# Retention with q and k turned by TensorE instead of by a DMA, and the three projection biases added by a matmul in PSUM

**Trace summary.** One profiled execution on the slowest core, in us unless ns is written; L12 is line 12 of the kernel. 1 busy time (PEld: TensorE's weight loads), 2 busy tenths in 40 slices (PEclk: granted clock), 3 DMA queues, 4 the chain that ended last, 5 costly groups with the idle time before them and its releaser, 6 DMA issues. The chain is left out here.

```text
span 1359.8 us, 21563 instructions
## 1 busy us (share of the span) xinstructions
PE 1232.0 (91%) x7438; PEld 653.3 (48%) x7438; DVE 964.6 (71%) x2041; ACT 675.4 (50%) x1410; POOL 227.6 (17%) x351
## 2 busy tenths in 40 slices
PE   7889999999999969689899999746479999999998
PEld 3434444444444424244344444323256666666664
DVE  6588777777779747667689578667688666666667
ACT  4565544454545433434345462223356766676662
POOL 2222222222121111112122100011081000000023
PEclk9999999999999979889899999877789999999999
DMA  6286888666665484955846432330186766567664
GB/s 249 63 208 171 212 215 207 171 156 148 155 148 141 116 132 117 124 109 135 133 119 172 101 86 55 47 63 16 40 301 226 262 224 228 202 234 255 224 209 132
DMA packets 200553, 214.36 MB, mean 158 GB/s; under 512 B 161527, under 2 KB 162039, under 8 KB 191520
## 3 DMA queue, kind: packets, MB, share of 16 engines
q1 hardware_dynamic: 174160, 125.52, 36.1%
q0 software_dynamic: 26320, 87.91, 22.4%
HBM read 162.72 MB, written 14.16 MB: 130 GB/s over the span
## 5 line engine op out<-in xcount | busy, mean ns | idle before, releaser
L72 PE MATMUL bank<-arena_sb 128*128 128x512 f16 (+1 forms) x1840 | 638.6, 348 | 15.7 <-DVE arena_sb L811 5.9
L73 PE MATMUL bank<-arena_sb 128*128 128x512 f16 (+1 forms) x1840 | 637.8, 347 | 0.0
L74 PE MATMUL bank<-arena_sb 128*128 128x512 f16 (+1 forms) x1840 | 637.5, 347 | 0.0
L72 PEld LDWEIGHTS bank<-arena_sb 128*128 128x128 f16 x1840 | 180.7, 98 | 180.9 <-issue 14.3
L74 PEld LDWEIGHTS bank<-arena_sb 128*128 128x128 f16 x1840 | 180.9, 98 | 159.4 <-issue 4.5
L73 PEld LDWEIGHTS bank<-arena_sb 128*128 128x128 f16 x1840 | 180.8, 98 | 157.8 <-issue 3.6
L759 ACT ACTIVATE arena_sb<-arena_sb 128x1 f32<-128x1 f32 x128 | 26.0, 203 | 376.2 <-DVE arena_sb L1205 376.2
L1871 DVE SCALAR_TENSOR_TENSOR arena_sb<-arena_sb 128x512 f16<-128x512 f32 x256 | 158.0, 685 | 15.5 <-ACT arena_sb L1730 8.9
L469 POOL DMA_DIRECT2D arena_sb<-ctx_t x128 | 68.9, 539 | 592.2 <-DVE arena_sb L811 576.5
L1170 DVE SCALAR_TENSOR_TENSOR XN_sb<-XN_sb,arena_sb,bank 128x512 f32<-128x512 f32 x128 | 95.4, 745 | 76.8 <-PE bank L74 75.8
L1197 DVE TENSOR_REDUCE arena_sb<-bank 128x1 f32<-128x512 f32 x128 | 87.7, 685 | 57.3 <-PE bank L74 57.3
(11 more groups left out here) (224 smaller groups left out, 1233.0 us busy)
## 6 DMA issues: line engine op xcount, KB each, us to landing
arena_sb<-fc SPq DMA_DIRECT2D x64, 1024.0 KB, 5.1
arena_sb<-ctx_t POOLq DMA_DIRECT2D x128, 256.0 KB, 4.0
arena_sb<-ctx_n POOLq DMA_DIRECT2D x128, 256.0 KB, 4.2
arena_sb<-w POOLq DMA_DIRECT2D x5, 1024.0 KB, 8.3
disp<-arena_sb SPq DMA_DIRECT2D x16, 256.0 KB, 4.8
arena_sb<-disp SPq DMA_DIRECT2D x7, 512.0 KB, 5.7
expert_out<-arena_sb SPq DMA_DIRECT2D x7, 512.0 KB, 3.3
arena_sb<-arena_sb SPq DMA_TRANSPOSE x144, 3.1
```

The costliest lines, as they stand in the source:

```text
L72: pe.matmul(out, left_hi, right_hi, start=first, stop=False)
L73: pe.matmul(out, left_hi, right_lo, start=False, stop=False)
L74: return pe.matmul(out, left_lo, right_hi, start=False, stop=last)
```

**Old kernel.**

| what | value |
|---|---|
| median of 3 runs | 1366.88 us (1364.44 to 1368.5) |
| the profiled execution | 1361.57 us, span 1359.8 us |
| TensorE matmul (PE) busy | 1232.0 us, 91% of the span |
| VectorE (DVE) busy | 964.6 us, 71% |
| ScalarE (ACT) busy | 675.4 us, 50% |
| mean granted TensorE clock | 0.952 of full speed |
| DMA transposes | 144 (128 of the cross attention, 16 of the retention), median 3.1 us from issue to landing |

**Computes.**

```python
x = x + _L0_xattn_ref(_layernorm(x), ctx_1024, W, b)        # 2 x 8192 context rows
x = x + _L0_attn_ref(_layernorm(x), Wq, bq, Wk, bk, Wv, bv, Wg, bg, Wo, bo, gn_w, gn_b)
x = x + _L0_ffn_ref(_layernorm(x), gate_w, fc1_w, fc1_b, fc2_w, fc2_b)
...
# inside _L0_attn_ref, 16 heads of 32
q = _heads(x @ Wq + bq)
k = _heads(x @ Wk + bk)
v = _heads(x @ Wv + bv)
q, k = _rotary_xpos(q, k)                 # xm * (cos * s) + _rotate_half(xm) * (sin * s)
mask = _decay_mask(S)                     # gamma ** (i - j), causal, normalised by row
scores = jnp.einsum('bhqd,bhkd->bhqk', q, k) * mask[None]
ret = jnp.einsum('bhqk,bhkd->bhqd', scores, v)
ret = (ret - mean) / jnp.sqrt(var + GN_EPS) * gn_w + gn_b   # mean and var of each head
return silu(x @ Wg + bg) * concat(ret) @ Wo + bo
```

**Patch.** The DMA transposes of q and k are gone from the retention. TensorE transposes q and k as float32 tiles through the identity into the PSUM banks of their projections (`turn`, 8 transposes for a tile of 128 tokens); ScalarE and VectorE read those banks and write the high and the low part of the turned tensors. The low and high part of k in its natural layout, which the state needs, are made apart (`kn_high`, `kn_low`), for three tiles of four. The biases are no longer added by VectorE: each projection begins with one more matmul whose contraction has two rows, constant weights of -64 and two float16 rows that together hold the bias, and the rotation and the split of v read PSUM with the scale folded in. The steps are renumbered to 17 slots for a tile, the loads of the rotation tables are spread one by one, and the steps of the gate, the group norm and the output projection move one unit earlier. The core of the diff:

```diff
-    STEPS = 18
+    STEPS = 17
...
+    minus = arena.take([P], F16)
+    bias_q = arena.take([D], F16)
...
-    flat = [{h: two.take([2 * D], F16) for h in HALVES}, {h: four.take([2 * D], F16) for h in HALVES}]
+    natural = [two.take([2 * D], F16), four.take([2 * D], F16)]
+    turned_q = [two.take([D]), four.take([D])]
...
+    over_bias = over(at_bias)
+    rounded = over(at_grown).take([D], F16)
+    bias_2 = {"q": bias_q, "k": over_bias.take([D], F16), "v": over_bias.take([D], F16)}
...
-            def step(i, r):
-
-                b = before(i)
-                if r in (5, 6):
-                    h = HALVES[r - 5]
-                    sp.wait_ge(sem[f"{h}_lo"], i + 1)
-                    if i == 0:
-                        sp.wait_ge(sem["score"], HALF)
-                    if i == 5:
-                        sp.wait_ge(sem["av"], UNITS)
-                    if b is not None:
-                        sp.wait_ge(sem["pv"], b + 1)
-                    sp.dma_start_transpose(turned_t[place(i)][h], flat[place(i)][h])\
-                        .then_inc(sem[f"{h}_t{i % 2}"], 16)
...
+            pool.memset(minus, -W_SCALE).then_inc(sem["minus"], 1)
...
-                act.wait_ge(sem[f"{h}_turn"], i + 1)
-                b = before(i)
+                z, b = place(i), before(i)
+                act.wait_ge(sem[f"{h}_tp"], i + 1)
                 if i == 0:
                     act.wait_ge(sem["score"], HALF)
                 if i == 5:
                     act.wait_ge(sem["av"], UNITS)
                 if b is not None:
-                    act.wait_ge(sem[f"{h}_t{b % 2}"], 16 * (b // 2 + 1))
-                    if h == "k" and b % QT < LAST:
-                        act.wait_ge(sem["growth"], states(b) + 1)
-                act.activation(flat[place(i)][h][:, 0:D], work[place(i)][:, 2 + HALVES.index(h), :], ACT.Copy)\
+                    act.wait_ge(sem["pv"], b + 1)
+                act.activation(turned_t[z][h][:, 0:GROUPS, :], tp[BANKS[z][HALVES.index(h)]][:, :, :], ACT.Copy)\
                    .then_inc(sem[f"{h}_hi"], 1)
 
+            def kn_high(i):
+
+                act.wait_ge(sem["k_turn"], i + 1)
+                if i == 5:
+                    act.wait_ge(sem["av"], UNITS)
+                if before(i) is not None:
+                    wait(act, sem["growth"], states(before(i) + 1))
+                act.activation(natural[place(i)][:, 0:D], work[place(i)][:, 3, :], ACT.Copy)\
+                   .then_inc(sem["kn_hi"], 1)
...
-                act.wait_ge(sem["v_b"], i + 1)
+                act.wait_ge(sem["qkv"], 3 * i + 3)
                 if i == 5:
                     act.wait_ge(sem["av"], UNITS)
                 if before(i) is not None:
                     act.wait_ge(sem["pv"], before(i) + 1)
-                act.activation(v[place(i)][:, 0, :], work[place(i)][:, 0, :], ACT.Copy).then_inc(sem["v_hi"], 1)
+                act.activation(v[place(i)][:, 0, :], bank[BANKS[place(i)][2]][:, :], ACT.Copy,
+                               scale=1 / W_SCALE).then_inc(sem["v_hi"], 1)
...
+                if n in (59, 60, 61):
+                    if n == 59:
+                        act.wait_ge(sem["bias_in"], 16)
+                    wait(act, sem["bias_2"], n - 59)
+                    act.activation(rounded, bias[:, n - 59, :], ACT.Copy).then_inc(sem["rounded"], 1)
...
-            def biases(i, h):
+                return turned_q[place(i)] if h == "q" else work[place(i)][:, 3, :]
+
+            def ready(i, h):
+
+                z = place(i)
+                dve.wait_ge(sem["qkv"], 3 * i + "qkv".index(h) + 1)
+                dve.wait_ge(sem[f"table_in{z}"], 64 * loads(i))
+                if i == 4:
+                    dve.wait_ge(sem["gated"], GROUPS)
+                if i == 5:
+                    dve.wait_ge(sem["score"], UNITS)
+
+            def cosine(i, h):
                 z, b = place(i), before(i)
-                if i == 0 and h == "q":
-                    dve.wait_ge(sem["bias_in"], 16)
-                    dve.wait_ge(sem["w_lo"], KD * N_W)
-                dve.wait_ge(sem["qkv"], 3 * i + "qkv".index(h) + 1)
-                if h == "q":
-                    if i == 4:
-                        dve.wait_ge(sem["gated"], GROUPS)
-                    if i == 5:
-                        dve.wait_ge(sem["score"], UNITS)
-                    if b is not None:
+                if b is not None:
+                    if h == "q":
+                        dve.wait_ge(sem["q_tp"], b + 1)
+                    else:
                         dve.wait_ge(sem["s_lo"], GH * (b + 1))
-                else:
-                    last = "q" if h == "k" else "k"
-                    dve.wait_ge(sem[f"{last}_swap"], 2 * (i + 1))
-                    dve.wait_ge(sem[f"{last}_cos"], i + 1)
-                dve.scalar_tensor_tensor(out=work[z][:, 0, :], in0=bank[BANKS[z]["qkv".index(h)]][:, :],
-                                         scalar=1 / W_SCALE, in1=bias[:, "qkv".index(h), :],
-                                         op0=ALU.mult, op1=ALU.add).then_inc(sem[f"{h}_b"], 1)
-
-            def cosine(i, h):
-                z = place(i)
-                if h == "q":
-                    dve.wait_ge(sem[f"table_in{z}"], 64 * loads(i))
-                dve.wait_ge(sem[f"{h}_b"], i + 1)
-                dve.tensor_tensor(row(i, h), work[z][:, 0, :], table[z][:, 2 * HALVES.index(h), :], ALU.mult)\
-                   .then_inc(sem[f"{h}_cos"], 1)
+                dve.scalar_tensor_tensor(out=row(i, h), in0=bank[BANKS[z]["qkv".index(h)]][:, :],
+                                         scalar=1 / W_SCALE, in1=table[z][:, 2 * HALVES.index(h), :],
+                                         op0=ALU.mult, op1=ALU.mult).then_inc(sem[f"{h}_cos"], 1)
 
             def swap(i, h):
-                z = place(i)
-                dve.wait_ge(sem[f"{h}_b"], i + 1)
+                z, b = place(i), before(i)
                 if h == "k":
                     dve.wait_ge(sem["q_turn"], i + 1)
-                a, b, c = (pairs(r) for r in (work[z][:, 1, :], work[z][:, 0, :],
+                elif b is not None:
+                    dve.wait_ge(sem["s_lo"], GH * b + 2)
+                a, b, c = (pairs(r) for r in (work[z][:, 1, :], bank[BANKS[z]["qkv".index(h)]][:, :],
                                               table[z][:, 2 * HALVES.index(h) + 1, :]))
                 for o in range(2):
-                    dve.tensor_tensor(a[:, :, o], b[:, :, 1 - o], c[:, :, o], ALU.mult)\
+                    dve.scalar_tensor_tensor(out=a[:, :, o], in0=b[:, :, 1 - o], scalar=1 / W_SCALE,
+                                             in1=c[:, :, o], op0=ALU.mult, op1=ALU.mult)\
                        .then_inc(sem[f"{h}_swap"], 1)
 
             def turn(i, h):
@@ -951,14 +957,21 @@
                    .then_inc(sem[f"{h}_turn"], 1)
 
             def low(i, h):
-                f = flat[place(i)][h]
+                z = place(i)
                 dve.wait_ge(sem[f"{h}_hi"], i + 1)
-                dve.tensor_tensor(f[:, D:2 * D], row(i, h), f[:, 0:D], ALU.subtract).then_inc(sem[f"{h}_lo"], 1)
+                dve.tensor_tensor(turned_t[z][h][:, GROUPS:2 * GROUPS, :], tp[BANKS[z][HALVES.index(h)]][:, :, :],
+                                  turned_t[z][h][:, 0:GROUPS, :], ALU.subtract).then_inc(sem[f"{h}_lo"], 1)
+
+            def kn_low(i):
+                f = natural[place(i)]
+                dve.wait_ge(sem["kn_hi"], states(i) + 1)
+                dve.tensor_tensor(f[:, D:2 * D], row(i, "k"), f[:, 0:D], ALU.subtract).then_inc(sem["kn_lo"], 1)
 
             def v_low(i):
                 z = place(i)
                 dve.wait_ge(sem["v_hi"], i + 1)
-                dve.tensor_tensor(v[z][:, 1, :], work[z][:, 0, :], v[z][:, 0, :], ALU.subtract)\
+                dve.scalar_tensor_tensor(out=v[z][:, 1, :], in0=bank[BANKS[z][2]][:, :], scalar=1 / W_SCALE,
+                                         in1=v[z][:, 0, :], op0=ALU.mult, op1=ALU.subtract)\
                    .then_inc(sem["v_lo"], 1)
 
...
-                if r in (1, 3):
-                    h = HALVES[r // 2]
-                    biases(i, h)
+                if r in (1, 2):
+                    h = HALVES[r - 1]
+                    ready(i, h)
                     cosine(i, h)
-                if r in (2, 4):
-                    h = HALVES[r // 2 - 1]
                     swap(i, h)
                     turn(i, h)
+                if r == 4:
+                    low(i, "q")
+                    if i % QT < LAST:
+                        kn_low(i)
                 if r == 5:
-                    biases(i, "v")
-                    low(i, "q")
-                if r == 6:
                     low(i, "k")
-                if r == 7:
                     v_low(i)
-                if r in (8, 9):
-                    mask(i, 2 * (r - 8))
-                if r in (10, 11):
-                    s_low(i, 2 * (r - 10))
+                if r in (7, 8):
```

(185 more changed lines are left out.)

3 lines of the change are left out of this document (2 added, 1 removed).

**Effect.** The kernel now needs 3.9% less time.

The changed kernel takes 1313.32 us (median of 4 runs, 1311.33 to 1315.33) against 1366.27 us for the kernel before (median of 4 runs): a ratio of 0.9612 with a 95% interval of 0.959 to 0.9634. The profiled execution has a span of 1312.1 us, and the mean granted clock rose from 0.952 to 0.972.

The account below looks back on a forecast made before the run. The prediction took TensorE to bound both places where the change acts. Savings of 33 (early wait), 19 (late wait) and 8 us (clock), less 12 us of new work, made 48 us less: 1319 us, range 1298 to 1347 us.

Parts of the forecast that it names:

- That TensorE bounds both places and stands idle ahead of the scores: Cross attention and late retention: TensorE is the bound, idle ahead of the score matmuls 37.8 us early, 31.3 us late.
- 33 of wait: Four early tiles: nearly all of TensorE's wait ahead of the score matmuls vanishes, 33 of 37.8 us.
- 8 of clock: Stretch at 500 to 620 us, clock 0.89 against 0.99 before: part of the loss comes back, about 8 us.
- 12 of new work: TensorE's added work: 16 groups of four float32 transposes cost 7 us, 24 bias matmuls 5 us.
- before the retention joins: Cross attention ahead of the retention: TensorE busy 385.70 of 400 us, so whatever stops it adds to the time.
- That TensorE's turn takes the wait away: Retention: short steps over TensorE, ScalarE, VectorE replace DMA transposes; 33 of 37.8 us go early, some 19 of 31.3 late.
- That the wait is the price of turning q and k by DMA: Retention scores: the late 31.3 us was put down to the DMA transposes, the early 37.8 us read as the same.
- 13 us forecast: Late retention: some 19 of 31.3 us of wait go, less about 6 us of new work.
- The step "24 bias matmuls at 0.22 us": Projections on TensorE: the added bias matmuls cost 0.22 us each, 5 us for all 24.
- The rival of round trips over three engines: At 16 turns of q and k TensorE waits 3 us each, 48 us: about 1372 us; chance of slower 0.04.

**Why the time was right and the reason only in part.**

**The main cause.** In the kernel before, two things fell together: the DMA transposes of q and k of a tile, which TensorE needs one unit of the cross attention later, and a burst of four loads of 256 KB for the rotation tables, issued within 1.6 us. At 470 to 500 us the share of the DMA engines was 1.04, against 0.74 at 100 to 300 us; the transposes of that stretch took 14.4 us to land (median) instead of 3.1, and TensorE, in order, waited 12.5 us ahead of the score matmuls (37.8 us over the four early tiles). The change takes both away, as it turns q and k on TensorE and spreads the loads, and either is enough to close the early holes. With the loads spread and nothing else changed the kernel took 1310.3 us against 1364.5. With the whole change but the early loads issued in bursts again it took 1315.8. With the whole change but q and k turned by DMA again it took 1315.8 as well. The changed kernel itself took 1313.3. And with nothing changed but the start of the early bursts, three units later, it took 1318.4.

**That TensorE bounds both places and stands idle ahead of the scores: right early, not late.** TensorE was busy 200 of 200 us at 100 to 300 us, and the 37.8 us of early waits went to 4.7 with the loads spread and to nothing listed in the changed kernel. The cross attention ended 29.7 us earlier, for 35 us forecast (33 of wait and 8 of clock, less half of the 12 of new work). In the late retention TensorE was busy only 57.7 of 94.0 us: there the chain of steps sets the time. The prediction's window for the cross attention "before the retention joins", 100 to 500 us with 385.70 us busy, already held the first hole, 487.4 to 499.8 us; that window's shortfall was mostly the hole itself.

**That TensorE's turn takes the wait away: right, but it was not the only way.** With TensorE's turn and the early loads in bursts, no wait ahead of the early scores is listed and the kernel took 1315.8 us, for 1319 forecast.

**That the wait is the price of turning q and k by DMA: this step failed.** The prediction never asked why a transfer that lands in 3.1 us kept TensorE waiting up to 17.3 us, though the diff also changed who else used the DMA engines, and its sum has no term for the table loads. With the loads spread, the DMA transposes of q and k land in 3.6 us (median of 16; 8.4 before), and TensorE's idle time ahead of the early scores is 4.7 us in all. So the turn and the biases in PSUM, the two things that the change is named for, add nothing to the spread loads: by the traces the changed kernel is 10.6 us behind them in the cross attention and 3.7 us ahead in the late retention. The forecast total came near because it was read from the size of the hole, which closes whichever way the coincidence is ended; that it held without the true cause of the slow transfers was in part luck.

**The contention.** At 478 to 502 us of the kernel before, the transposes of SyncE's queue and the loads of GpSimd's took 64.5% and 50.9% of the 16 engines' time, together more than the window holds, and both landed in about 14 us. The Trainium skill, "DMA: Bandwidth & Descriptors", section "Issuing engines are not separate DMA queues", states that transfers issued by the sync and the gpsimd engine run on the same 16 DMA engines and interleave. The trace agrees with it, as both queues slowed together.

**TensorE or DMA for a transpose.** Here four float32 transposes cost TensorE 0.44 us between matmuls, and a DMA transpose of a whole q costs it next to nothing where it lands before its use. The Trainium skill, "VectorE: DVE Perf Modes", section "The three transpose paths", gives 390 ns for a 128x128 bf16 transpose on TensorE and 1309 ns by DMA. No run here measured that bf16 pair.

**Clock: right in kind.** The window at 500 to 620 us ran at 0.89 of full speed behind the holes, and at 1.00 in the changed kernel. In the kernel with spread loads the waits fell by 33.1 us and the cross attention by 40.4 us; the 7.3 us between are close to the 8 us forecast for the clock, though other work is in them too.

**Late retention: 13 us forecast, 16.5 measured, with another split.** The forecast gave all of it to the turn (19 us less about 6 of new work). In the changed kernel the waits ahead of scores and transposes there are 9.9 us for 31.3, which is 21.4 us less. But with the loads issued in pieces and the DMA turn kept, 12.7 of the 16.5 us are already there (81.2 us for 94.0), and the late transposes land in 3.3 us instead of 5.8 (medians). With all else of the change in place, TensorE's turn makes the late retention 3.5 us shorter, and the cross attention 5.1 us longer.

**New work: one term mis-sized.** A group of four transposes costs 0.44 us (forecast 0.43). A bias matmul costs 0.41 us, not 0.22: from the start of the matmul ahead to its own there are 0.32 us, and 0.31 to the next. All 24 took 7.3 us by the medians and 9.4 us by the traces, for 5 forecast. The step "24 bias matmuls at 0.22 us" priced an odd shape by its neighbours; why this shape costs more was not tried.

**The rival of round trips over three engines did not come.** It had TensorE wait 3 us at each of the 16 turns; in the changed kernel it waited 2.3 us in all ahead of its transposes, at two of the turns. The rival's 1372 us does not follow from its terms either: 48 us of such waits against the net 48 us saved give back the time before, about 1367.

**What stays open.** The part from the late retention to the end took 413.6 us in the kernel before, 416.5 with the loads spread alone and 414.5 with the early bursts moved, in code that is the same, and 412.0 in the changed kernel. So single traces differ by some 3 us without a cause in the code: 6.9 us between the loads spread alone and the changed kernel at the end of the late retention shrink to 2.4 us of span (1309.7 and 1312.1), and the medians do not order these two kernels. Why the four early bursts of before cost so unequally (12.5, 17.3, 6.8 and 1.2 us) was not tried, nor were the late bursts of the kernel before put into the changed kernel, or TensorE's turn into the kernel before without the biases in PSUM.

**What to carry to other kernels.**

When an engine waits for a transfer that takes several times its usual time, look at what else is in the DMA queues then, before replacing the transfer: the cheapest cure may be another start time for someone else's load, here one number worth 46 us. Loads that are not needed at once should go out one by one, or behind the transfer that is needed next. And when a change has several parts, price each part of the diff: the smallest one may be enough alone.

**What the runs showed of the hardware that was not expected.**

- Beside the cross attention's traffic and the transposes of q and k, 1 MB more issued within 1.6 us raised the median landing of transfers of both queues from about 3 to 4 us to about 14 us, and the disturbance outlasted the burst by more than 20 us (issued by 477.8 us, the hole ends at 499.8).
- In that stretch the issuing slowed too: SyncE's second transpose of q and k took 4.11 us to issue, and 1.23 us in the kernel with the loads spread.

```profile
482.48 4.11 SPq L443 DMA_TRANSPOSE arena_sb<-arena_sb  x1
```

```profile
479.74 1.23 SPq L443 DMA_TRANSPOSE arena_sb<-arena_sb  x1
```

- A matmul of 2 rows by 512 columns between matmuls of 128 rows costs 0.41 us, nearly twice a full one (0.22 us).
